# A decoder layer with routed experts: the tile pipeline's order of work, and the cross attention's subtraction moved to POOL

## What was changed

The subtraction of the row maximum goes from VectorE to POOL, between the roots of the first layer norm and the bias add, and VectorE's maximum waits for POOL's subtraction of the tile before it. The order of the pieces in a turn changes on four engines. On ACT the first guess comes behind the first half of the probabilities, the router's copy ahead of the queries, and the exponential ahead of the second guess. On VectorE the masked scores come ahead of the second normalisation, and the router's logits ahead of the head division. On TensorE the router's transposes and product come forward, around the query product.

```diff
@@ -537,6 +537,11 @@
                 then_newton(pool.tensor_scalar(one(slope), one(slope), -0.5, 1.5, ALU.mult, ALU.add))
                 pool.tensor_tensor(one(inv_sd), one(slope), one(guess), ALU.mult).then_inc(s_root2[n], 1)
 
+            def below_maximum(t):
+
+                pool.wait_ge(s_cmax, t + 1)
+                pool.tensor_tensor(CLG[:, t % 2], CLG[:, t % 2], CMX[:, t % 2].to_broadcast([P, H, CL]), ALU.subtract).then_inc(s_csub, 1)
+
             def output_bias(t):
 
                 pool.wait_ge(s_xs, t + 1)
@@ -545,6 +550,9 @@
             for i in range(NT + ROUTE):
                 if i < NT:
                     roots(0, i)
+                if 0 <= i - SCORE < NT:
+                    below_maximum(i - SCORE)
+                if i < NT:
                     output_bias(i)
                 if 0 <= i - MIX < NT:
                     roots(1, i - MIX)
@@ -798,24 +806,24 @@
                 at = lambda late: 0 <= i - late < NT
                 if at(PROBS):
                     probs_out(i - PROBS, 0)
+                if at(0):
+                    guesses(0, i)
                 if at(QUERY):
                     rows_out(i - QUERY)
                 if at(PROBS):
                     probs_out(i - PROBS, 1)
+                if at(ROUTE):
+                    routed_out(i - ROUTE)
                 if at(QUERY):
                     queries(i - QUERY)
-                if at(0):
-                    guesses(0, i)
                 if at(PROBS):
                     heads_out(i - PROBS)
                 if at(MIX):
                     mixed_out(i - MIX)
-                if at(ROUTE):
-                    routed_out(i - ROUTE)
+                if at(SCORE):
+                    exponential(i - SCORE)
                 if at(MIX):
                     guesses(1, i - MIX)
-                if at(SCORE):
-                    exponential(i - SCORE)
             act.wait_ge(s_route, 12)
             act.activation(rc["e"][:], rc["d"][:], ACT.Exp).then_inc(s_gap, 1)
 
@@ -1157,12 +1165,9 @@
             def maximum(t):
 
                 dve.wait_ge(s_clog, t + 1)
+                if t >= 2:
+                    dve.wait_ge(s_csub, t - 1)
                 dve.tensor_reduce(CMX[:, t % 2], CLG[:, t % 2], AX.X, ALU.max).then_inc(s_cmax, 1)
-
-            def below_maximum(t):
-
-                dve.wait_ge(s_cmax, t + 1)
-                dve.tensor_tensor(CLG[:, t % 2], CLG[:, t % 2], CMX[:, t % 2].to_broadcast([P, H, CL]), ALU.subtract).then_inc(s_csub, 1)
 
             def heads_divided(t):
 
@@ -1197,24 +1202,22 @@
                 at = lambda late: 0 <= i - late < NT
                 if at(0):
                     heads_in(i)
+                if at(SCORE):
+                    masked(i - SCORE)
                 if at(ROUTE):
                     kept(i - ROUTE)
-                if at(SCORE):
-                    masked(i - SCORE)
                 if at(0):
                     attended(i)
                 if at(SCORE):
                     maximum(i - SCORE)
                 if at(0):
                     rows(i)
-                if at(SCORE):
-                    below_maximum(i - SCORE)
+                if at(ROUTE):
+                    logits(i - ROUTE)
                 if at(PROBS):
                     heads_divided(i - PROBS)
                 if at(MIX):
                     mixed(i - MIX)
-                if at(ROUTE):
-                    logits(i - ROUTE)
 
 
             count = [0]
@@ -1734,8 +1737,12 @@
                     rows_turn(i - QUERY)
                 if at(PROBS):
                     probs_turn(i - PROBS, 1)
+                if at(ROUTE):
+                    router_turn(i - ROUTE)
                 if at(QUERY):
                     query_product(i - QUERY)
+                if at(ROUTE):
+                    router_product(i - ROUTE)
                 if at(PROBS):
                     cross_values(i - PROBS)
                 if at(MIX):
@@ -1744,9 +1751,6 @@
                     cross_turn(i - PROBS)
                 if at(MIX):
                     mixed_product(i - MIX)
-                if at(ROUTE):
-                    router_turn(i - ROUTE)
-                    router_product(i - ROUTE)
 
             pe.wait_ge(s_route, NSHARES)
             pe.matmul(PS[:, 3, 0:NT * 2 * E], ONES[:], SW[:].rearrange("p t e -> p (t e)"), start=True, stop=True)
```

## The computation

```python
x = _layernorm(x + attn(x))                       # tile pipeline: n = 0
q, k, v = heads(x @ Wq + bq), heads(ctx @ Wk + bk), heads(ctx @ Wv + bv)
logits = einsum('bhqd,bhkd->bhqk', q, k) / sqrt(16) - mask * FMAX
w = softmax(logits, axis=-1)                      # 16 heads x 77 keys for each row
x = _layernorm(x + merge(w @ v) @ Wo + bo)        # tile pipeline: n = 1
router_logits = x @ router_w.T                    # 8 logits for each row
```

## The kernel as it stood

| | before |
|---|---|
| time, median of 3 runs | 1197.68 us (1195.85 to 1198.91) |
| profiled execution: time, and its span | 1198.7 us, 1196.8 us |
| PE busy over the span | 974.1 us (81%) |
| DVE busy | 716.9 us (60%) |
| ACT busy | 656.5 us (55%) |
| POOL busy | 355.1 us (30%) |
| chain that ended last | PE 66%, DVE 13%, issue 9%, ACT 7%, POOL 3% |
| from 560 to 660 us: PE, DVE, ACT, POOL busy | 79.03, 56.11, 46.13, 27.42 us |
| from 560 to 660 us: granted TensorE clock | 0.88 |
| from 660 to 720 us: PE busy, granted TensorE clock | 38.66 us, 0.68 |

### Its profile

The page is one execution under the profiler, slowest core; times in us unless marked ns, Lnnn a source line. Parts: engine busy times, 40 slices in busy tenths (PEclk is TensorE's granted clock), DMA queues, the critical chain, the costliest instruction groups (busy, mean ns, idle before and its releaser), DMA issues.

```text
span 1196.8 us, 22735 instructions
## 1 busy us (share of the span) xinstructions
PE 974.1 (81%) x8268; PEld 790.7 (66%) x8268; DVE 716.9 (60%) x1137; ACT 656.5 (55%) x931; POOL 355.1 (30%) x439
## 2 busy tenths in 40 slices
PE   4566999997664997777877752899999999999990
PEld 3443444446443775566666631899999999999980
DVE  5885101104798997556565538667766766766732
ACT  3355888895454553354444422565665665675533
POOL 1340000000547554223222102233343344343321
PEclk9787999999887998798888765899999999999995
DMA  7000000002000000000000024567657666667515
GB/s 215 1 0 1 1 1 1 2 1 70 1 0 2 0 0 1 1 1 19 2 18 1 18 89 151 215 188 241 194 183 236 202 184 228 207 195 214 165 18 149
DMA packets 38382, 102.20 MB, mean 85 GB/s; under 512 B 6699, under 2 KB 27768, under 8 KB 29496
## 3 DMA queue, kind: packets, MB, share of 16 engines
q1 hardware_dynamic: 29496, 89.40, 21.6%
q0 software_dynamic: 8832, 12.06, 5.5%
HBM read 89.00 MB, written 12.45 MB: 85 GB/s over the span
## 4 chain that ended last, share of the span: by engine, by line
PE 66%; DVE 13%; issue 9%; ACT 7%; POOL 3%; DMA 2%; DVEq 0%; SPq 0%; ACTq 0%; POOLq 0%
PE PS L1766 11%; PE PS L1768 11%; PE PS L1767 11%; PE PS L1488 6%; PE PS L1474 5%; PE PS L1671 3%; PE PS L1445 3%; PE PS L1632 2%; PE PS L1549 2%; PE PS L1647 1%; ACT CPT L745 1%; PE PS L1522 1%; PE PS L1472 1%; PE PS L1524 1%; PE PS L1459 1%
## 5 line engine op out<-in xcount | busy, mean ns | idle before, releaser
L1766 PE MATMUL PS<-XH,WH 128*128 128x256 f32 x736 | 212.1, 288 | 1.7 <-DVE XL L1353 1.4
L1767 PE MATMUL PS<-XL,WH 128*128 128x256 f32 x736 | 209.8, 285 | 0.0
L1768 PE MATMUL PS<-XH,WL 128*128 128x256 f32 x736 | 209.8, 285 | 0.0
L1349 DVE TENSOR_TENSOR WL<-RAWW,WH 128x2048 fp32r<-128x2048 f32 x69 | 157.8, 2288 | 28.1 <-ACT WH L829 28.1
L685 ACT ACTIVATE RS<-PS 128x1024 f32<-128x1024 f32 x144 | 140.0, 1022 | 22.8 <-PE PS L1488 19.4
L1766 PEld LDWEIGHTS PS<-XH,WH 128*128 128x128 f32 x736 | 143.1, 194 | 2.3 <-DVE XL L1353 1.8
L1767 PEld LDWEIGHTS PS<-XL,WH 128*128 128x128 f32 x736 | 143.1, 194 | 0.0
L1768 PEld LDWEIGHTS PS<-XH,WL 128*128 128x128 f32 x736 | 142.9, 194 | 0.0
L829 ACT CAST WH<-RAWW 128x2048 fp32r<-128x2048 f32 x69 | 131.1, 1900 | 16.4 <-DMA RAWW<-in_experts 16.4
L840 ACT ACTIVATE SG<-PS 128x512 f32<-128x512 f32 x92 | 55.1, 598 | 118.8 <-PE PS L1768 117.8
L1361 DVE TENSOR_TENSOR HF<-SG,PS 128x512 f32<-128x512 f32 x92 | 62.9, 683 | 86.7 <-ACT SG L840 86.7
(11 more groups left out here) (241 smaller groups left out, 2102.9 us busy)
## 6 DMA issues: line engine op xcount, KB each, us to landing
RAWW<-in_experts SPq DMA_DIRECT2D x69, 1024.0 KB, 4.9
X<-in_x SPq DMA_DIRECT2D x4, 512.0 KB, 5.5
OA<-in_x SPq DMA_DIRECT2D x4, 512.0 KB, 3.7
XD<-X SPq DMA_DIRECT2D x4, 512.0 KB, 2.9
YA<-X SPq DMA_DIRECT2D x4, 512.0 KB, 5.3
X<-YA SPq DMA_DIRECT2D x4, 512.0 KB, 5.6
out<-X SPq DMA_DIRECT2D x4, 512.0 KB, 3.0
XR<-XD,NOW POOLq DMA_INDIRECT x46, 4.3
```

The costliest lines, as they stand in the source:

```text
L1349: dve.tensor_tensor(WL[par][:, w, :], RAWW[:, w, :], WH[par][:, w, :].bitcast(F32), ALU.subtract).then_inc(s_wlo, 1)
L1766: pe.matmul(into, hs, hm, start=start, stop=False, skip_group_check=True)
L1767: pe.matmul(into, hs, lm, start=False, stop=False, skip_group_check=True)
L1768: return pe.matmul(into, ls, hm, start=False, stop=stop, skip_group_check=True)
```

## Expected

A loop through all engines bound the 13.55 us tile; once loosened, TensorE would bind at 11.5 us. Eleven tiles at 2.05 us (22.5 us) plus about 5 us took 1197.7 to 1170 us, 8 in 10 between 1157 and 1183.

## On the chip

Run time went down by 2.9%.

| | before | changed |
|---|---|---|
| time, median | 1198.3 us (1195.85 to 1199.18, 4 runs) | 1163.25 us (1160.61 to 1165.63, 4 runs) |
| ratio to before | | 0.971, 95% interval 0.9684 to 0.9736 |
| span of the profiled execution | 1196.8 us | 1163.8 us |
| PE, DVE, ACT, POOL busy | 974.1, 716.9, 656.5, 355.1 us | 948.3, 723.2, 655.0, 373.8 us |
| start of the first and the last output projection | 471.40, 651.15 us | 472.07, 623.68 us |

What follows compares the result with a forecast made beforehand.

Steps and rivals of the forecast that it cites:

- a loop from ACT's late guess over POOL's root to VectorE's rows ends the tile: Steady tile pipeline: a loop through all engines sets the 13.55 us period; POOL waits 3.89 us, VectorE 3.92 us.
- the early guess loosens it: On ACT, the first guess can start right after the first probability copy, about 2.6 us earlier.
- the subtraction's 1.35 us leave VectorE: On VectorE, ahead of the head division: moving the subtraction to POOL takes 1.35 us, start to start, off VectorE.
- the subtraction takes 3.2 to 4.1 us on POOL and stays off the path: On POOL: 1232 elements take 3.2 to 4.1 us; POOL works some 7 us of 11.5, so the path is unaffected.
- The rival: POOL subtracts at its bias add's rate, 8.9 us, setting a 15 us period; kernel about 1215 us; slower given 0.05.
- TensorE's own 10.7 us a turn then bind: Steady tiles: the loosened loop would give near 9.5 us, but TensorE's 10.7 us busy time binds; 11.5 us expected.
- 0.8 us of stalls: On TensorE, between the two halves of the transposes: about 0.8 us of stall besides its 10.7 us.
- filling and draining give about 5 us: Filling and draining tiles: the exponential no longer waits behind the second guess, giving about 5 us more.
- the logits copy, no longer last, loosens a third link: In the steady tile's loop: the logits copy no longer stands last, one of three loosened links; no separate size given.
- The total of a steady turn: Steady tile period: 11.5 us expected instead of 13.55 us, 2.05 us less, over 11 steady tiles 22.5 us.

## Afterwards

### Why the prediction was right, and in which steps it was wrong

The measured 1163.25 us lie inside the forecast of 1157 to 1183 us, 7 us below its likeliest value of 1170 us. The main cause is the early first guess on ACT: moved alone it took the kernel from 1199.0 to 1171.2 us, 28 of the 37 us that the whole new order gives (1162.2 us with the subtraction left on VectorE). It works in two ways. It shortens the waits, and by that it lets TensorE's clock stay at its 2.4 GHz level: with TensorE kept at full clock in the old order a period is 11.92 us where it was 13.5 us, and with the early guess it is 11.26 us. The exponential moved ahead of the second guess as well brought 1164.8 us, so these two moves on ACT give nearly all of it.

- That a loop from ACT's late guess over POOL's root to VectorE's rows ends the tile, and that the early guess loosens it: right. VectorE's wait for the root fell from 3.92 to 0.54 us, and to 0.37 us with the guess moved alone.
- That the subtraction's 1.35 us leave VectorE and so shorten the loop: wrong. On VectorE in the new order it costs nothing (1162.2 us against 1163.25 us, a period of 10.93 us both times), and on POOL in the old order it makes the kernel slower, 1208.9 against 1199.0 us. The step overlooked that VectorE's normalisation of the rows, which POOL's last operation of the root releases, then runs beside POOL's subtraction, which follows that operation: it takes 2.31 us and not 0.41 us, so VectorE loses 1.9 us to save 1.35 us. The trace before had a sign of it: POOL's bias add took 1.85 us beside VectorE's subtraction and takes 0.72 us without it. The Trainium skill, "SBUF — State Buffer", section "Who interferes with whom", says that VectorE and GpSimd share one pair of ports as an exclusive lock, and that the one that issues second blocks until the first is done. The trace agrees in the main: POOL's subtraction starts at 562.62 us, the rows are issued at 562.70 us and end 0.14 us after it. That is less than the 0.41 us that they take alone, so part of them ran beside POOL.
- That the subtraction takes 3.2 to 4.1 us on POOL and stays off the path: off the path it stayed, and the size was off, 2.25 us. The estimate scaled POOL's larger operations by their elements; the four of 1024 elements behind it took 2.34 to 3.32 us each. The rival, POOL at the bias add's rate and the kernel at 1215 us, read a rate from an operation that was mostly waiting; without the wait it takes 0.72 us for 256 elements.
- That TensorE's own 10.7 us a turn then bind, which with 0.8 us of stalls gives 11.5 us: both terms were mis-sized. The 10.7 us were counted at a clock of 0.87, with some 3 us of the turn at the 1.2 GHz level. At full clock TensorE is busy for 8.98 us of a turn, and it still waits 1.96 us in it, so it does not bind alone; before it waited 2.80 us. The period is 10.93 us, 2.6 us less than the 13.55 us and not 2.05 us; over the 11 turns that were counted it is 2.36 us a turn, 26.0 us and not 22.5 us. Six transposes a turn that nobody reads, added to the kernel before in TensorE's waits, kept the clock full and brought it from 1199.0 to 1180.4 us, with a period of 11.92 us: about 1.6 us of the old period were the clock. The Trainium skill, "TensorE: Matmul & The Clock Gate", section "What's actually happening", says that the slow clock is the default and that a monitor of recent activity releases the full one; by that, work without use can make a kernel faster, which the run with the transposes bears out.
- That filling and draining give about 5 us, since the exponential no longer waits behind the second guess: the size came out, 6.2 us in all (2.2 us filling, 4.7 us draining, the start 0.7 us later), but not by this reason alone, and in part by luck. In the drain TensorE's waits for the exponential did go (3.9 us before), but the router's transposes, moved early in the turn, wait 6.6 us for the second layer norm's rows where they waited 1.6 us. Its idle time there rose from 16.1 to 17.4 us, and what fell is its busy time, 44.4 to 38.4 us, at a higher clock. The drain also fell, from 60.6 to 54.9 us with the guess moved alone and to 54.4 us with the extra transposes alone, where the exponential had not been moved. With the guess moved, the exponential moved too took it on from 54.9 to 49.7 us and the kernel from 1171.2 to 1164.8 us; in the changed kernel it is 55.8 us, since the wait of the router's transposes gives that back.
- That the logits copy, no longer last, loosens a third link: only together with other moves. TensorE's wait for it, 0.91 us a turn, is gone. But with the guess moved, the router's pieces moved too made the kernel 9.6 us slower, 1180.8 against 1171.2 us. What they are worth in the steady turns of the changed kernel was not measured alone.

The total of a steady turn came near the forecast because two errors ran against each other. The forecast took 2.0 us of waits off TensorE's turn and nothing off its busy time; in the trace the waits fell by 0.84 us and the busy time by 1.77 us. The loop was read rightly; that the sum came out near is in good part luck.

### What to carry to other kernels

In a pipeline over several engines, look first for a tiny operation behind long ones in an in-order queue, with another engine waiting for its result: here 0.5 us of work placed some 2.6 us earlier in ACT's queue gave 28 us, much of it because TensorE's clock no longer fell. Moving elementwise work from VectorE to POOL was no relief here, where VectorE's next operation ran beside it and took 1.9 us longer: check what will be in flight at the same time, not busy shares. And before TensorE's busy time is taken as a floor, read its granted clock in the same stretch, since a shorter wait can raise the clock and lower the floor.

### What the runs showed of the hardware

- A 128x256 tensor_scalar of VectorE issued 0.08 us behind a POOL operation of 2.25 us took 2.31 us (the median of the 16 tiles); the same one took 0.41 us with nothing on POOL. The other way round, POOL's 128x256 add took 1.85 us beside a VectorE subtraction of 1.44 us, and 0.72 us without it.
- POOL subtracts 128x1232 fp32 with a broadcast operand in 2.25 us, 1.8 ns an element, while its four 128x1024 adds in the kernel before took 2.34 to 3.32 us. What made those differ was not looked into.
- TensorE's clock fell to its 1.2 GHz level in each of the last ten turns with an output projection in the kernel before. In the turn shown above no wait of its matmuls for another engine was over 0.91 us; the last two stretches of 1 us in it had TensorE busy for 0.54 and 0.20 us. Six transposes of 128x128 a turn, 1.0 us of work in the waits, kept the 2.4 GHz level over all steady turns (granted clock 1.00 from 507.58 to 638.27 us).
